# Second edge stage of a graph network: exponents written to PSUM, four products packed into two PSUM banks

## The edit

The exponents `ex` move from SBUF to a PSUM bank: ScalarE writes them there, VectorE reads them there for the sum and for the weighting. To free the banks, `pA` holds its four products in two banks, two per bank; TensorE signals after every second product and waits for VectorE's additions by pairs; VectorE's additions, ScalarE's one-hot buffers and GpSimd's gathers wait on the counts of pairs.

```diff
--- before.py
+++ after.py
@@ -1593,11 +1593,13 @@
         prod = sb("h_prod", [P, PAIRS, 2 * CH, D])
         sc = sb("h_sc", [P, COLS, HEADS])
         smax = sb("h_smax", [P, COLS])
-        ex = sb("h_ex", [P, COLS, HEADS])
         ssum = sb("h_ssum", [P, COLS])
         minus = sb("h_minus", [P, COLS])
         pK = ctx.enter_context(nc.psum_tensor("h_pK", [P, GROUP, CH, D], F32))
-        pA = ctx.enter_context(nc.psum_tensor("h_pA", [P, GROUP, 512], F32))
+        pA = ctx.enter_context(nc.psum_tensor("h_pA", [P, PAIRS, 2, D], F32))
+
+        ex = ctx.enter_context(nc.psum_tensor("h_ex", [P, 512], F32))[:, 0:COLS * HEADS].rearrange(
+            "p (c h) -> p c h", h=HEADS)
         m_idx = s.sem("h_idx")
         m_g = [[s.sem(f"h_g{r}_{n}") for n in range(PAIRS)] for r in range(DEEP)]
         m_row = [s.sem(f"h_row{u}") for u in (0, 1)]
@@ -1632,9 +1634,9 @@
                         g.wait_ge(m_idx, 2 * i + k + 1)
                         g.sem_inc(s.passed, 1)
                     for n in range(COLS):
-                        if n % CH == 0 and not (first(i) and u < DEEP):
-
-                            g.wait_ge(m_agg, (b - DEEP) * GROUP + n // CH + 1)
+                        if n % (2 * CH) == 0 and not (first(i) and u < DEEP):
+
+                            g.wait_ge(m_agg, (b - DEEP) * PAIRS + n // (2 * CH) + 1)
                             g.sem_inc(s.passed, 1)
                         if r == DEEP - 1 and n == 0:
                             fetch_indices(b + 1, 1 - k)
@@ -1685,13 +1687,14 @@
                         pe.wait_ge(m_oh, b * GROUP + n + 1)
                         if n % 2 == 0:
                             pe.wait_ge(m_V, b * PAIRS + n // 2 + 1)
-                        if before(i, u, WIDE):
-
-                            pe.wait_ge(m_acc, (b - 1) * GROUP + n + 1)
+                            if before(i, u, WIDE):
+
+                                pe.wait_ge(m_acc, (b - 1) * GROUP + n + 2)
                         for j in range(CH):
-                            last = pe.matmul(pA[:, n, 0:D], OH[:, u % 2, n * CH + j, :], R[:, u % DEEP, n, j, D:],
+                            last = pe.matmul(pA[:, n // 2, n % 2, :], OH[:, u % 2, n * CH + j, :], R[:, u % DEEP, n, j, D:],
                                              start=j == 0, stop=j == CH - 1)
-                        last.then_inc(m_agg, 1)
+                        if n % 2:
+                            last.then_inc(m_agg, 1)
 
                 def step(i, u, left=None):
                     if before(i, u, WIDE):
@@ -1724,7 +1727,7 @@
                     act.wait_ge(m_dcol, number(i, u) + 1)
                     if not (first(i) and u < 2):
 
-                        act.wait_ge(m_agg, (number(i, u) - 1) * GROUP)
+                        act.wait_ge(m_agg, (number(i, u) - 1) * PAIRS)
                     for n in range(COLS):
                         last = act.activation(OH[:, u % 2, n, :], s.iota[:, :], ACT.Abs, bias=dcol[:, u % 2, n:n + 1],
                                               scale=-1.0)
@@ -1752,7 +1755,7 @@
                     if ahead:
                         select_rows(*after(i, u, WIDE, 2))
                     act.wait_ge(m_d, b + 1)
-                    act.activation(ex[:, :, :], sc[:, :, :], ACT.Exp, scale=float(HD) ** -0.5).then_inc(m_ex, 1)
+                    act.activation(ex, sc[:, :, :], ACT.Exp, scale=float(HD) ** -0.5).then_inc(m_ex, 1)
                     select_columns(i, u)
 
                 for u in (0, 1):
@@ -1784,12 +1787,12 @@
                 def add(i, u, tiles, n):
 
                     count = number(i, u) * GROUP + n
-                    v.wait_ge(m_agg, count + 1)
+                    v.wait_ge(m_agg, number(i, u) * PAIRS + n // 2 + 1)
                     if n or before(i, u, WIDE):
 
                         v.wait_ge(m_acc, count)
                     acc = s.acc[:, ds(tiles[n], 1), 0:D]
-                    v.tensor_tensor(acc, acc, pA[:, n:n + 1, 0:D], ALU.add).then_inc(m_acc, 1)
+                    v.tensor_tensor(acc, acc, pA[:, n // 2, n % 2:n % 2 + 1, :], ALU.add).then_inc(m_acc, 1)
 
                 def step(i, u, left=None):
                     b = number(i, u)
@@ -1821,7 +1824,7 @@
                     if past:
 
                         v.wait_ge(m_oh, b * GROUP)
-                    v.tensor_reduce(ssum[:, :], ex[:, :, :], X, ALU.add).then_inc(m_v, 1)
+                    v.tensor_reduce(ssum[:, :], ex, X, ALU.add).then_inc(m_v, 1)
                     fill(3)
                     v.wait_ge(m_v, b * LINKS + 3)
                     v.reciprocal(ssum[:, :], ssum[:, :]).then_inc(m_r, 1)
```

## The program it belongs to

```python
q = (x @ Wq.T + bq).reshape(N, NUM_HEADS, HEAD_DIM)
k = (x @ Wk.T + bk).reshape(N, NUM_HEADS, HEAD_DIM)
v = (x @ Wv.T + bv).reshape(N, NUM_HEADS, HEAD_DIM)
score = jnp.einsum('ehd,ehd->eh', q[src], k[dst]) / np.sqrt(HEAD_DIM)
attn = jax.nn.softmax(score, axis=1)          # over the 8 heads of an edge
m = v[src] * attn[:, :, None]
h = jax.ops.segment_sum(m, dst, num_segments=N).reshape(N, DIM)
```

## Baseline

| what | value |
|---|---|
| median of 3 runs | 7140.75 us |
| profiled execution, its own time | 7138.93 us |
| its span | 7137.0 us |
| mean granted TensorE clock | 0.828 |
| busy: PE, DVE, ACT, POOL | 81%, 68%, 51%, 60% |
| 5000 to 5500 us: DVE busy, POOL busy | 418.69 us, 388.96 us |
| 5000 to 5500 us: DMA engines' busy share | 0.84, 268 GB/s |
| aggregating products (L1692), mean of one | 450 ns, x3712 |
| GpSimd's gathers (L1641) idle ahead, put down to these products | 78.7 us |
| GpSimd's index copies (L1625) | x76, mean 550 ns, one alone 0.37 us |

### Profiler output for the unedited kernel

How to read it: one execution, slowest core, us unless ns; L and a number is a source line. 1 busy time by engine, 2 the same in 40 slices (tenths; PEclk the granted TensorE clock), 3 DMA queues, 4 the chain that set the end, 5 groups by cost and what they waited for, 6 DMA issues and landing times. The chain is left out here.

```text
span 7137.0 us, 137773 instructions
## 1 busy us (share of the span) xinstructions
PE 5793.8 (81%) x27521; PEld 4720.3 (66%) x27523; DVE 4872.1 (68%) x15126; ACT 3639.2 (51%) x10138; POOL 4265.4 (60%) x4853
## 2 busy tenths in 40 slices
PE   7698899988888874999988777777777777776499
PEld 4477777777777750999955666666656666654398
DVE  5677777777777765333366888888888888878622
ACT  4344444444444433333313777777777777764133
POOL 4677777777777753000013777777777777754122
PEclk9667766676777665999999899899899999887599
DMA  5444444444444445111156888888888888865211
GB/s 145 115 129 129 128 130 128 130 128 129 129 128 130 128 129 187 49 55 53 52 172 214 270 268 268 266 271 275 267 269 269 266 265 269 266 213 188 84 55 47
DMA packets 628642, 1211.87 MB, mean 170 GB/s; under 512 B 107668, under 2 KB 334856, under 8 KB 628582
## 3 DMA queue, kind: packets, MB, share of 16 engines
q0 software_dynamic: 244608, 752.35, 35.3%
q1 hardware_dynamic: 299348, 343.26, 15.8%
q10 hardware_dynamic: 84626, 115.60, 4.7%
HBM read 1074.36 MB, written 136.43 MB: 170 GB/s over the span
## 5 line engine op out<-in xcount | busy, mean ns | idle before, releaser
L1641 POOL DMA_INDIRECT h_R<-qv_d,h_idx x1856 | 1894.9, 1021 | 555.2 <-issue 463.6
L652 POOL DMA_INDIRECT e_R<-hq_d,e_idx x1856 | 1803.7, 972 | 558.1 <-issue 555.2
L1692 PE MATMUL h_pA<-h_R,h_OH 128*128 128x256 f32 x3712 | 1061.6, 450 | 550.2 <-ACT h_OH L1740 448.1
L719 PE MATMUL e_pA<-e_R,e_W 128*128 128x256 f32 x3712 | 1443.8, 572 | 0.0
L1692 PEld LDWEIGHTS h_pA<-h_R,h_OH 128*128 128x128 f32 x3712 | 827.5, 228 | 783.9 <-ACT h_OH L1740 443.4
L719 PEld LDWEIGHTS e_pA<-e_R,e_W 128*128 128x128 f32 x3712 | 1098.6, 303 | 256.0
L1677 PE MATMUL h_pK<-h_kt,h_OHT 128*128 128x256 f32 x3712 | 861.6, 383 | 79.0 <-DVE h_prod L1768 63.3
L1677 PEld LDWEIGHTS h_pK<-h_kt,h_OHT 128*128 128x128 f32 x3712 | 704.0, 191 | 197.7 <-DVE h_prod L1768 87.3
L1768 DVE TENSOR_TENSOR h_prod<-h_pK,h_R 128x1024 f32<-128x1024 f32 x464 | 561.8, 1220 | 369.8 <-DMA h_R<-qv_d,h_idx 352.1
L757 ACT ACTIVATE e_ab<-e_dab 128x8 f32<-128x8 f32 x232 | 48.4, 209 | 1381.3 <-DVE e_dab L869 1381.3
L1740 ACT ACTIVATE h_OH<-h_OH,h_ssum,h_minus 128x128 f32<-128x128 f32 x1856 | 739.5, 480 | 7.8
(11 more groups left out here) (317 smaller groups left out, 8714.6 us busy)
## 6 DMA issues: line engine op xcount, KB each, us to landing
h_kt<-k_d SPq DMA_DIRECT2D x928, 128.0 KB
e_drow<-drow_d SPq DMA_DIRECT2D x232, 256.0 KB
h_drow<-drow_d SPq DMA_DIRECT2D x232, 256.0 KB, 5.3
e_R<-hq_d,e_idx POOLq DMA_INDIRECT x1856
h_R<-qv_d,h_idx POOLq DMA_INDIRECT x1856, 4.5
x_d<-f_x ACTq DMA_DIRECT2D x98, 256.0 KB, 2.4
gxrow<-x_d SPq DMA_DIRECT2D x98, 256.0 KB, 2.6
qv_d<-p_qvk ACTq DMA_DIRECT2D x98, 256.0 KB, 2.1
```

What stands on the lines that cost most here:

```text
L652: g.indirect_dma_start(R[:, r, n // CH, n % CH, 0:D + 1], None, s.hq_d[:, :], bass.IndirectOffsetOnAxis(ap=idx[:, h, u % IRUN, n:n + 1], a ...
L719: last = pe.matmul(pA[:, u % 2, half, n % 2, :], W[:, u % 2, n * CH + j, :], R[:, u, n, j, 0:D], start=j == 0, stop=j == CH - 1)
L1641: g.indirect_dma_start(R[:, r, n // CH, n % CH, :], None, s.qv_d[:, :], bass.IndirectOffsetOnAxis(ap=idx[:, k, r, n:n + 1], axis=0)).then_ ...
L1692: last = pe.matmul(pA[:, n, 0:D], OH[:, u % 2, n * CH + j, :], R[:, u % DEEP, n, j, D:], start=j == 0, stop=j == CH - 1)
```

## A guess before measuring

GpSimd's gather issue was taken to bound the second edge stage; 134 us from gathers and some 10 us from index copies gave 7141 - 144, about 7000 us, range 6975 to 7070.

## On the chip

Run time went down by 2.3%.

The changed kernel takes 6980.95 us (median of 4 runs, 6979.02 to 6981.77) against 7141.09 us before: ratio 0.9771, 95% interval 0.9758 to 0.9783. The profiled spans are 6978.1 and 7137.0 us, 158.9 us apart.

The account below looks back on a forecast made before the run.

Parts of the forecast that it names:

- What sets the pace: Second edge stage: GpSimd's gathers set the pace, 2490 us or 10.7 us a group, and VectorE follows.
- What held GpSimd up: Second edge stage: VectorE's weighting, with two SBUF inputs, holds GpSimd up by about 0.6 us a group.
- The gathers' term: Second edge stage: 1856 gathers fall from their mean of 1.021 us to the median of 0.949, gaining 134 us.
- The index copies' term: GpSimd's index copies, whose time also swells beside the weighting: a gain of some 10 us.
- VectorE's margin: Second edge stage: VectorE is busy well under 9 us a group; the new period, about 10.1 us, exceeds its need.
- Slower weighting: VectorE's weighting with exponents in PSUM: 1.22 us against 1.20, costing 0.03 us a group off the path.
- The feared losses: Some gain lost to busy DMA engines; or first gathers wait 0.9 us longer, 209 us, giving 7205 us (slower: 0.05).

## Looking back

### Why the prediction was right

**The main cause.** In the second edge stage GpSimd's issue of eight gathers a group is the pace-setter, and VectorE's weighting of the gathered rows, as long as both its inputs were in SBUF, made any gather or index copy that started while it ran wait. With the exponents in PSUM the gathers lost 132.4 us of busy time and the index copies 25.5 us, together 157.9 us; the stage became 157.4 us shorter, and the kernel went from 7141.09 to 6980.95 us. With the exponents alone put back in SBUF, the banks and waits as changed, it took 7134.03 us (ratio to the kernel before 1.0); with the exponents in both places and only the weighting reading the SBUF copy, 7140.46 us (1.0001).

**What sets the pace: right.** The prediction read it from GpSimd having no idle time but its 0.30 us issue gap, while VectorE waited 352 us for gathered rows. An unused VectorE product added to each group of the changed kernel, 157.2 us of work with one input in PSUM, left the ratio at 0.9768 against 0.9771. The same product with both inputs in SBUF made the gathers 20.1 us longer and the kernel 22.1 us slower than with the PSUM input.

**What held GpSimd up: right.** The prediction read it from two neighbouring gathers, 1.97 us beside the weighting and 0.95 us beside the product that has one input in PSUM. Over the whole stage of the kernel before, 245 of the 1856 gathers started beside a weighting, with a mean of 0.55 us over the plain length; beside the added product of 0.68 us it was 0.19 us with two SBUF inputs and 0.00 us with one input in PSUM. The Trainium skill, page "SBUF — State Buffer", section "Who interferes with whom", has the rule: a VectorE instruction with two SBUF inputs contends with a GpSimd instruction that reads SBUF. The traces agree for the gather, which has its indices in SBUF, by these three means. The Trainium skill, page "SBUF — State Buffer", section "SBUF: two separate sides", says that of such a pair the one that starts first has the shared ports for its whole instruction and the other blocks. The traces agree for the order in which VectorE is first. They differ for the other order: a gather that had started 0.22 us ahead of a two-SBUF-input product of 0.68 us ran on for another 0.72 us, and the product was not longer for it (0.68 us, the length it has with a PSUM input too).

**The gathers' term: right in size.** The mean less the median, 0.072 us, times 1856 gave 134 us; 132.4 were measured.

**The index copies' term: mis-sized.** The prediction put it, without a working, at "some 10 us"; it measured 25.5. The only length of a single copy given ahead of it was 0.37 us, and that copy was itself beside a weighting, with 0.31 us of it left (kernel before):

```profile
5013.08 2.31 DVE L1781 TENSOR_TENSOR h_R<-h_R,h_ex 128x1024 f32<-128x1024 f32 x2
...
5015.08 0.37 POOL L1625 COPY h_idx<-src_t 128x24 int32 x1
```

A copy's plain length is 0.214 us (mean after, 0.203 to 0.222), against a mean of 0.541 before, over 78 copies. With 25.5 in place of 10 the forecast's own sum, 7141 - 144 = 6997, would have been 6981.5 us; the other 3 us of the 19 between the forecast and the measured 6981 are its rounding to 7000.

**VectorE's margin: overstated.** The prediction took VectorE's busy time to be "well under 9 us" a group. Its busy share before, 418.69 of 500 us, times 10.73 us a group is 9.0 us, and after the change it is still 9.0 us of 10.06. The conclusion held, with about 1 us a group left rather than more.

**Slower weighting: wrong sign, no weight.** The weighting was expected to take 1.22 us, as the product does; it took 1.196 us in place of 1.203.

**The feared losses: absent.** The prediction feared for the DMA engines; they went from a share of 0.84 to 0.88 and from 268 to 287 GB/s, and the gathers still issued without a pause. It gave 7205 us for the case that GpSimd, once faster, stood at the wait for a pair of rows in each group. It stood there in none: worked out from the trace of the kernel after, the first gather into a buffer started at least 1.6 us, and in the median 7.0 us, after the products it waits for had ended. The idle time ahead of gathers that the profile puts down to those products, 23.5 us in 77 pieces, is the same gap of 0.30 us each that every gather has. With signals and gather waits by single rows again, the kernel took 6967.86 us, ratio 0.9761 (0.9744 to 0.9777), an interval that overlaps that of the change (0.9758 to 0.9783).

### What to carry to other kernels

Where GpSimd issues DMAs without a pause, look at the spread of their lengths, not at the mean: a maximum of twice the median, lined up in the timeline with a VectorE instruction that reads two SBUF operands, is time on the path that no wait row shows (here 132.4 us). Moving one small operand of that instruction to PSUM removed it all (157 us here); with it left in SBUF, cutting the VectorE instruction into shorter ones got 117 us of it, at 0.4 us a group more VectorE time. To tell which engine sets the pace, add harmless work to the one in doubt.

### What the runs showed that was not expected

A gather is held only by the VectorE instruction that is running when it starts, and by what is left of that instruction less 0.13 us (0.64 us left, 0.51 extra; 1.17 left, 1.04 extra). One already under way when a two-SBUF-input instruction begins is not held: of 1611 gathers that did not start inside a weighting, one was over 0.05 us longer than plain, the first of the stage, which is so in every kernel. So the cost grew faster than the length of the VectorE instruction. One product of 0.68 us a group cost 22 us, where proportion to the weighting (157 us for about 2.4 us a group) would have made it 44; and with the exponents in SBUF, eight instructions with 2.72 us of total length cost the gathers and copies 117 us less than two with 2.31 us.

The gather seems to need what it shares with VectorE only at its start. Where gather and weighting began within 0.03 us of each other in the kernel before, it was either the gather that was held (1.97 to 2.01 us) or the weighting: some gathers that began 0.01 to 0.03 us after it still took 0.95 us, and that weighting took 1.27 to 1.29 us in place of 1.17 to 1.22. So a gather holds VectorE for about 0.1 us at most (an estimate from 1.29 less 1.17 us). That it reads its indices in that time would fit; no run tested what it does there.
